# State-space stage: decay exponents from running sums that TensorE spreads over the partitions

## What was changed

Instead of spreading the log decay over the triangle on VectorE and GpSimd, TensorE makes the running sums themselves. `running_sums` multiplies the log decay with the triangle into 8 partitions (one per head) by 256 tokens; `sums_split` rounds them on VectorE and keeps the remainder. For each head, a product with `pick` (ones in the row of that head) copies its sums lcs[l] over all 128 partitions, behind the mask, so that a group is one mask product and two products for each of its two or four heads. The part -lcs[s], which is one number per partition, is made by `sums_by_token` (a transpose of the sums by TensorE), negated by ScalarE, and given to the exponential as its bias. There is therefore one exponential per head and block, 16 for an element. The sums use PSUM columns that the output product uses too, so the output product waits for the split.

```diff
-    m.later, m.ones_r, m.ident_r = (sb(n, [P, P], FP32R) for n in ("later", "ones_r", "ident_r"))
-    m.masked = sb("masked", [P, P], FP32R)
-    m.upto = sb("upto", [P, P])
+    m.upto, m.ones_r, m.ident_r = (sb(n, [P, P], FP32R) for n in ("upto", "ones_r", "ident_r"))
+    m.masked = sb("masked", [P, S], FP32R)
+    m.pick = sb("pick", [P, HEADS, P], FP32R)
...
+    ch.mark(nc.vector.tensor_copy(m.upto[:, :], m.upto32[:, :]))
+    ch.mark(nc.vector.tensor_copy(m.pick[0:HEADS, :, :], k.ident[0:HEADS, 0:HEADS].unsqueeze(2).broadcast_to([HEADS, HEADS, P])))
...
+GROUP_HEADS = ((0, 1), (2, 3), (0, 1, 2, 3), (4, 5), (6, 7), (4, 5, 6, 7))
+GROUP_COLS = tuple(slice(0 if len(heads) == 2 else P, S) for heads in GROUP_HEADS)
...
-        auh, aul = sb("auh", [P, BLK, HEADS, P], FP32R), sb("aul", [P, BLK, HEADS, P], FP32R)
+        csh, csl = sb("csh", [P, S], FP32R), sb("csl", [P, S], FP32R)
+        neg = sb("neg", [P, BLK, HEADS])
...
+        cs_ps, col_ps = misc[0:HEADS, 0:S], d_ps[:, 1, 0:BLK * HEADS]
...
-                def exponents(b, half, kinds):
-                    if half == 0 and 0 in kinds:
-                        pe.wait_ge(q.auh_ready, 2 * b + 2)
-                        pe.wait_ge(q.aul_ready, 2 * b + 2)
-                    over = [P, 4, P]
-                    for kind in kinds:
-                        j = 3 * half + kind
-                        hh = slice(4 * half, 4 * half + 4)
-                        blk, left = ((0, m.later), (1, m.ones_r), (1, m.later))[kind]
+                def running_sums(b):
+
+                    pe.wait_ge(q.a_ready, b + 1)
+                    pe.wait_ge(q.xtok_ready, b)
+                    first, second = cs_ps[:, 0:P], cs_ps[:, P:S]
+                    nc.tensor.matmul(first, ah[:, 0, :], m.upto[:, :], start=True, stop=False)
+                    nc.tensor.matmul(first, al[:, 0, :], m.upto[:, :], start=False, stop=True)
+                    nc.tensor.matmul(second, ah[:, 0, :], m.ones_r[:, :], start=True, stop=False)
+                    nc.tensor.matmul(second, al[:, 0, :], m.ones_r[:, :], start=False, stop=False)
+                    nc.tensor.matmul(second, ah[:, 1, :], m.upto[:, :], start=False, stop=False)
+                    nc.tensor.matmul(second, al[:, 1, :], m.upto[:, :], start=False, stop=True).then_inc(q.cs_psum, 1)
+
+                def sums_by_token(b):
+
+                    pe.wait_ge(q.csl_ready, b + 1)
+                    pe.wait_ge(q.w_ready, 2 + 6 * b)
+                    for t in range(BLK):
+                        out, cols = col_ps[:, t * HEADS:(t + 1) * HEADS], slice(t * P, (t + 1) * P)
+                        nc.tensor.matmul(out, csh[0:HEADS, cols], m.ident_r[0:HEADS, 0:HEADS], start=True, stop=False)
+                        last = nc.tensor.matmul(out, csl[0:HEADS, cols], m.ident_r[0:HEADS, 0:HEADS], start=False, stop=True)
+                    last.then_inc(q.col_psum, 1)
+
+                def exponents(b, groups):
+                    for j in groups:
                         out = d_ps[:, j % 2, :]
+                        if j == 0:
+                            pe.wait_ge(q.csl_ready, b + 1)
+                        if j == 1:
+                            pe.wait_ge(q.neg_ready, b + 1)
                         pe.wait_ge(q.w_ready, 6 * b + j + 1)
-                        nc.tensor.matmul(out, left[:, :], auh[:, blk, hh, :], start=True, stop=False)
-                        nc.tensor.matmul(out, left[:, :], aul[:, blk, hh, :], start=False, stop=False)
-                        if kind == 1:
-                            nc.tensor.matmul(out, m.later[:, :], ah[:, 0, hh].unsqueeze(2).broadcast_to(over), start=False, stop=False)
-                            last = nc.tensor.matmul(out, m.later[:, :], al[:, 0, hh].unsqueeze(2).broadcast_to(over),
-                                                    start=False, stop=True)
-                        else:
-                            last = nc.tensor.matmul(out, m.ident_r[:, :], m.masked[:, :].unsqueeze(1).broadcast_to(over),
-                                                    start=False, stop=True)
+                        heads, wide, cols = GROUP_HEADS[j], GROUP_COLS[j].stop - GROUP_COLS[j].start, GROUP_COLS[j]
+                        by_head = out.rearrange("p (h l) -> p h l", l=wide)
+                        nc.tensor.matmul(by_head, m.ident_r[:, :], m.masked[:, 0:wide].unsqueeze(1).broadcast_to([P, len(heads), wide]),
+                                         start=True, stop=False)
+                        for i, h in enumerate(heads):
+                            here = by_head[:, i, :]
+                            nc.tensor.matmul(here, m.pick[0:HEADS, h, :], csh[0:HEADS, cols], start=False, stop=False)
+                            last = nc.tensor.matmul(here, m.pick[0:HEADS, h, :], csl[0:HEADS, cols], start=False, stop=h == heads[-1])
                         last.then_inc(q.d_psum, 1)
...
                         project_x(b + 1, 1 - u)
+                        running_sums(b + 1)
                         project_bc(b + 1, 1 - u, 0)
                     if mixes:
                         cb_pair(b, u, 1)
                     if gates:
                         pe.wait_ge(q.xtok_ready, b + 1)
+                        if ahead >= 1:
+                            pe.wait_ge(q.csl_ready, b + 2)
                         project_out(b - 1)
                     if ahead >= 1:
                         project_bc(b + 1, 1 - u, 1)
-                        exponents(b + 1, 0, (0, 1, 2))
-                        exponents(b + 1, 1, (0,))
+                        sums_by_token(b + 1)
+                        exponents(b + 1, (0, 1, 2, 3))
                     if mixes:
                         cb_pair(b, u, 2)
                         mix_quad(b, u, 0)
                     if ahead >= 1:
                         project_bc(b + 1, 1 - u, 2)
-                        exponents(b + 1, 1, (1, 2))
+                        exponents(b + 1, (4, 5))
                         project_bc(b + 1, 1 - u, 3)
...
-                def weights(b, u, half, kinds):
+                def token_sums(b):
+                    act.wait_ge(q.col_psum, b + 1)
+                    act.wait_ge(q.w_ready, 2 + 6 * b)
+                    nc.scalar.activation(neg[:, :, :].rearrange("p t h -> p (t h)"), col_ps, ACT.Copy, scale=-1.0).then_inc(q.neg_ready, 1)
+                    act.wait_ge(q.neg_ready, b + 1)
+
+                def weights(b, u, groups):
 
                     act.wait_ge(q.y_psum, 8 * b)
-                    for kind in kinds:
-                        j = 3 * half + kind
+                    for j in groups:
                         act.wait_ge(q.d_psum, 6 * b + j + 1)
-                        bank = d_ps[:, j % 2, :].rearrange("p (h l) -> p h l", l=P)
-                        nc.scalar.activation(w[:, u, 4 * half:4 * half + 4, kind * P:(kind + 1) * P], bank, ACT.Exp).then_inc(q.w_ready, 1)
+                        heads, wide, cols = GROUP_HEADS[j], GROUP_COLS[j].stop - GROUP_COLS[j].start, GROUP_COLS[j]
+                        block = 0 if wide == S else 1
+                        to = slice(block * S, block * S + wide)
+                        for i, h in enumerate(heads):
+                            last = nc.scalar.activation(w[:, u, h, to], d_ps[:, j % 2, i * wide:(i + 1) * wide], ACT.Exp,
+                                                        bias=neg[:, block, h:h + 1])
+                        last.then_inc(q.w_ready, 1)
...
                         bc_hi(b + 1, 1 - u, 1)
-                        weights(b + 1, 1 - u, 0, (0, 1, 2))
-                        weights(b + 1, 1 - u, 1, (0,))
+                        token_sums(b + 1)
+                        weights(b + 1, 1 - u, (0, 1, 2, 3))
                         bc_hi(b + 1, 1 - u, 2)
-                        weights(b + 1, 1 - u, 1, (1, 2))
+                        weights(b + 1, 1 - u, (4, 5))
                         bc_hi(b + 1, 1 - u, 3)
...
                     dve.wait_ge(q.ln_ready, b + 1)
-                    dve.wait_ge(q.d_psum, 6 * b)
+                    dve.wait_ge(q.cs_psum, b)
...
-                def a_upto(b, t):
-
+                def sums_split(b):
+                    dve.wait_ge(q.cs_psum, b + 1)
                     dve.wait_ge(q.d_psum, 6 * b)
-                    nc.vector.tensor_tensor(auh[:, t, :, :], m.upto[:, :].unsqueeze(1).broadcast_to([P, HEADS, P]),
-                                            ah[:, t, :].bitcast(FP32).unsqueeze(2).broadcast_to([P, HEADS, P]), ALU.mult)\
-                        .then_inc(q.auh_ready, 1)
+                    nc.vector.tensor_copy(csh[0:HEADS, :], cs_ps).then_inc(q.csh_ready, 1)
+                    dve.wait_ge(q.csh_ready, b + 1)
+                    nc.vector.tensor_tensor(csl[0:HEADS, :], cs_ps, csh[0:HEADS, :].bitcast(FP32), ALU.subtract).then_inc(q.csl_ready, 1)
...
                         log_decay(b + 1)
-                        a_upto(b + 1, 0)
```

(35 more changed lines are left out.)

## The program it belongs to

```python
proj = rms(hidden, g_in) @ W_in.T            # z, x, B, C and the step input dt_raw
x  = silu(causal_conv(x) + conv_b)
dt = softplus(mean over a head of (dt_raw @ W_dt.T + b_dt))
logA = -dt * exp(A_log)                      # [batch, token, head], all negative
lcs  = cumsum(logA)                          # running sum over tokens
M    = where(l >= s, exp(lcs[l] - lcs[s]), 0)
y    = ((C[l] . B[s]) * M) @ x               # per head, the reference in chunks of 64
y    = (y + x * D) * silu(z)
out  = residual + rms(y, g_out) @ W_out.T
```

## Baseline

| what | value |
|---|---|
| time, median of 3 runs | 1735.51 us (1734.78 to 1739.78) |
| the profiled execution's own time | 1733.61 us |
| span of its profile | 1731.8 us |
| mean granted TensorE clock over the span | 0.82 |
| TensorE matmul (PE), share of the span | 66% |
| VectorE (DVE) | 70% |
| ScalarE (ACT) | 44% |
| GpSimd (POOL) | 49% |

### Profiler output for the unedited kernel

One profiled execution on the slowest core, in us unless ns is written; L12 is line 12 of the kernel. 1 busy time (PEld: TensorE's weight loads), 2 busy tenths in 40 slices (PEclk: granted clock), 3 DMA queues, 4 the chain that ended last, 5 costly groups with the idle time before them and its releaser, 6 DMA issues. The chain is left out here.

```text
span 1731.8 us, 21661 instructions
## 1 busy us (share of the span) xinstructions
PE 1150.4 (66%) x6542; PEld 923.4 (53%) x6542; DVE 1213.0 (70%) x2494; ACT 760.7 (44%) x1588; POOL 843.0 (49%) x734
## 2 busy tenths in 40 slices
PE   3629990177888787876369940367646999956665
PEld 2517880166666666655258830144432888843444
DVE  3746764568778787766437745699846999947994
ACT  2508884365555645534158844233334121213331
POOL 3753663333333333225726652166532989824663
PEclk9999995588788878885579975588958999977887
DMA  5765863000000000001358731000000001110001
GB/s 146 265 244 178 278 219 114 1 1 1 0 0 0 0 0 0 0 1 35 129 178 278 274 123 49 0 1 0 1 8 0 13 15 22 25 25 0 0 1 49
DMA packets 73837, 115.78 MB, mean 67 GB/s; under 512 B 28272, under 2 KB 53472, under 8 KB 66848
## 3 DMA queue, kind: packets, MB, share of 16 engines
q1 hardware_dynamic: 62592, 95.95, 17.3%
q0 software_dynamic: 9088, 18.89, 3.1%
q10 hardware_dynamic: 2080, 0.02, 0.1%
HBM read 77.90 MB, written 36.93 MB: 66 GB/s over the span
## 5 line engine op out<-in xcount | busy, mean ns | idle before, releaser
L869 POOL DMA_INDIRECT moe_z<-moe_arena x156 | 166.3, 1066 | 139.1 <-DVE moe_arena L844 100.1
L671 POOL DMA_INDIRECT moe_xg<-moe_arena,route_idx x128 | 125.8, 983 | 63.6 <-issue 36.6
L836 DVE TENSOR_TENSOR moe_rounded<-moe_arena,moe_rounded 128x512 fp32r<-128x512 f32 (+1 forms) x184 | 112.4, 611 | 59.5 <-ACT moe_arena L803 56.8
L1639 POOL TENSOR_TENSOR ssm_l_aul<-ssm_upto,ssm_l_al 128x1024 fp32r<-128x1024 f32 x32 | 89.3, 2809 | 94.1 <-DVE ssm_l_al L1517 94.1
L2189 POOL TENSOR_TENSOR attn_v<-attn_e,attn_qkvw 128x1024 f32<-128x1024 f32 x64 | 112.4, 1790 | 28.2 <-PE attn_sum L2217 14.2
L1800 PE MATMUL fp_g_ps<-fp_wg,fp_xqt 128*128 128x352 f32 x128 | 72.2, 657 | 67.1 <-DVE fp_h L1925 55.4
L2217 PE MATMUL attn_sum<-attn_v,const_ident 128*128 128x256 f32 x512 | 114.8, 381 | 0.3
L803 ACT ACTIVATE moe_arena<-moe_banks,moe_w 128x512 f32<-128x512 f32 (+1 forms) x184 | 114.6, 625 | 0.0
L2217 PEld LDWEIGHTS attn_sum<-attn_v,const_ident 128*128 128x128 f32 x512 | 95.4, 190 | 15.1 <-POOL attn_v L2189 2.8
L802 ACT ACTIVATE moe_rounded<-moe_banks,moe_w 128x512 fp32r<-128x512 f32 (+1 forms) x138 | 86.4, 626 | 31.9 <-PE moe_banks L753 20.8
L1402 ACT ACTIVATE ssm_l_w<-ssm_l_d 128x512 f32<-128x512 f32 x96 | 57.4, 598 | 79.1 <-PE ssm_l_d L1271 57.4
(11 more groups left out here) (361 smaller groups left out, 3937.3 us busy)
## 6 DMA issues: line engine op xcount, KB each, us to landing
moe_w<-moe_wpack SPq DMA_DIRECT2D x46, 1032.0 KB, 5.5
moe_arena<-moe_xg SPq DMA_DIRECT2D x32, 264.0 KB, 4.9
moe_wpack<-moe_rounded SPq DMA_DIRECT2D x8, 1024.0 KB, 4.8
moe_arena<-moe_z SPq DMA_DIRECT2D x16, 512.0 KB, 3.9
moe_xg<-moe_arena SPq DMA_DIRECT2D x20, 264.0 KB, 5.7
moe_arena<-in_L_ffn_w_dram SPq DMA_DIRECT2D x16, 256.0 KB, 6.0
moe_z<-moe_arena POOLq DMA_INDIRECT x156
moe_xg<-moe_arena,route_idx POOLq DMA_INDIRECT x128
```

Source lines behind the costliest of these rows:

```text
L671: nc.gpsimd.indirect_dma_start(m.xg[:, :], bass.IndirectOffsetOnAxis(ap=idx[:, j, i:i + 1], axis=0), rows[:, j, i, :], None).then_inc(m.sc ...
L836: nc.vector.tensor_tensor(hl[:, i, cols], h[:, i, cols], hh[:, i, cols].bitcast(FP32), ALU.subtract).then_inc(m.hl_ready, 1)
L869: nc.gpsimd.indirect_dma_start(m.z[:, :], bass.IndirectOffsetOnAxis(ap=xb[:, b % XBUFS, i, D:D + 1].bitcast(INT32), axis=0), orow[:, b % O ...
L1639: nc.gpsimd.tensor_tensor(aul[:, t, :, :], m.upto[:, :].unsqueeze(1).broadcast_to([P, HEADS, P]), al[:, t, :].bitcast(FP32).unsqueeze(2).b ...
```

## Measured

Run time went up by 9.6%.

| kernel | median us | runs |
|---|---|---|
| before | 1737.64 | 4 (1734.78 to 1741.05) |
| after | 1906.67 | 4 (1890.42 to 1916.57) |

The ratio is 1.0963, 95% interval 1.0881 to 1.1044: the changed kernel is about 169 us slower. The prediction had 1745 us in a range of 1715 to 1772.

What follows compares the result with a forecast made beforehand. The state-space stage was taken to run at the pace of a round crossing all engines once per batch element. About +0.7 us for each of some 15 rounds, about +10 us, gave 1745 us, range 1715 to 1772.

Steps and rivals of the forecast that it cites:

- 0.8 - 0.3 + 0.3: Per state-space round: exponents start 0.8 us later, fewer columns save 0.3, ScalarE's added exponentials show 0.3; near +0.7 us.
- The relay: State-space round, log decay at 524.31 us to exponents near 531.1: sums, B/C projection, eviction, splits, output product; 0.8 us later.
- The columns of the exponents: TensorE's exponent products in a state-space round: columns fall from 10,240 to 9,216, worth some 0.3 us at the lower clock.
- ScalarE's 16 exponentials: State-space round: 16 exponentials instead of 6, 5.6 us for 3.6, about 0.3 us showing behind the last two groups.
- The other side: State-space round: shorter waits keep the clock up, the round loses 1.2 us or more, about 1716 us; faster 0.34.
- one wait of 2.50 us: State-space round before the change: TensorE waits 2.50 us for GpSimd's product before it starts the exponents.

## Review

### Why the prediction was wrong

**The direction was right, the size was not.** Forecast: 10 us slower (1745 us); measured: 169 us slower (1906.67 for 1737.64 us). The direction is luck as far as the reason goes: the forecast got it from a few tenths of a microsecond for each round in the order of the work, and the loss came from TensorE's clock. (The terms of its sum, 0.8 - 0.3 + 0.3, also add up to 0.8 us for a round, 12 us in all, and not to 0.7.)

**The step that failed: the clock was carried over from the trace of before.** The prediction priced the new work at the clock that the old work had and put a loss of clock at nothing, without a reason; it summed only what moved in the order of the engines, +0.7 us for a round (one batch element). Measured was +11.1 us for a round (26.77 to 37.85 us), while the mean granted clock in the stage fell from 0.82 to 0.58; 26.77 x 0.82 and 37.85 x 0.58 are both near 22. The main cause of the loss is that TensorE runs most of the round at its lower level of 1.2 GHz. Two parts of the change do that, each by itself, as the runs show:

- The products that copy the sums over the partitions use 8 of TensorE's 128 rows. With these products padded with zeros to 128 rows, and nothing else changed, the kernel took 1809.04 us, 98 us less, and the clock came back while they ran. With the waits out of the way instead and 8 rows kept (1813.88 us), the clock was full when they began and fell 1.7 to 4.4 us later, in the midst of products without a break.
- TensorE has two new waits: for the log decay, ahead of the running sums, and for VectorE's split of the sums into rounded part and remainder, ahead of the output product (1.74 and 1.39 us in one round). They take the clock down ahead of the exponents: in the six rounds that came to them at full clock, it fell within 2 us of the end of one of the two. Moving the running sums behind other work and out of the PSUM columns of the output product, with 8 rows kept, took 93 us away; the waits themselves are 31 us long in all (19.2 and 11.8).

With both put right the kernel took 1696.16 us (one run), 43 us less than the kernel before beside it (1739.06), at a clock of 0.95 and 24.2 us a round. So the plan of the change, less work on VectorE and GpSimd, could have paid; the two parts above cost 211 us against it (1906.67 less 1696.16).

**It is the height of the products, not the gaps between products of different height.** A weight load for 8 or 64 rows stood idle behind a product of 128 rows (22.0 and 22.6 us in 350 us of the stage; 0.0 with 128 rows throughout), so the gaps were a rival. Two kernels without the waits part them. With every product of the exponents at 8 rows, and so without these gaps (it leaves out most of the mask and the part -lcs[s]), the clock still fell while they ran (0.67 in the stage, 1786.12 us, one run). With one product in each group at 8 rows, and the gaps kept, it stayed full while they ran (0.88 in the stage, 1741.78 us, one run); that one product still cost 46 us against 128 rows throughout (1696.16 us). Half the height was no help: with 64 rows and the waits kept the kernel took 1920.5 us (one run) at 0.57. How the effect grows between 64 and 128 rows was not tried.

**The relay was sized well.** The relay is the chain from the log decay over the running sums and their split to the output product and the exponents. Forecast was that the output product could start 3.9 us behind the log decay; it started 3.64 us behind it, behind two waits in the places that were named. The exponents were to start 6.8 us behind it and started 8.53 us behind it, since TensorE ran at the lower clock from about 637.5 us on: from the start of the output product to the exponents it took 4.89 us (636.39 to 641.28), against 3.19 us at full clock with the waits gone and 128 rows (559.11 to 562.30).

**The columns of the exponents were mis-sized.** They were to be 9,216 for 10,240 and 0.3 us cheaper. The first four groups took 8.24 us for 5.84, both at the lower level: 2.4 us more at one clock, the largest error of the sum beside the clock itself. A spreading product of 128 columns took 0.21 us there, as long as one of 256, and the change of height added a gap in each group.

**ScalarE's 16 exponentials were sized right**: 5.6 us forecast, and by the timeline four pairs of 0.84 us and two fours of 1.14 us, 5.6 us. They are not the limit; ScalarE waits for TensorE before them.

**The other side.** The strongest case for a gain was that one wait of 2.50 us, split into two shorter ones, would no longer take the clock down. The opposite held: two shorter waits took it down, and the exponents behind them did not bring it back.

### What to carry to other kernels

When work is moved onto TensorE, price its clock and not only its columns: look in the trace at what the engine does before the granted clock falls and rises, and ask what the new products and waits do to that. Here a product of 8 rows took as long as one of 128 rows (0.21 us for 256 columns at the lower clock); where such products fill much of a stretch, padding the operands with zero rows can cost no time and give the clock back, as it did here (98 us). In an engine that works in order, put a product that waits for another engine behind work that is ready, and give its result PSUM columns that nothing else waits for.

### What the runs showed of the hardware that was not expected

- Spreading products of 8 rows did not hold the clock at 2.4 GHz, with PE busy 5.00 of 5.00 us, and those of 64 rows gave a stage clock of 0.57 for 0.58 with 8; the same products padded with zeros to 128 rows did (stage clock 0.67 for 8 rows and 0.95 for 128, both without the two waits).
- A product of 8 rows and 256 columns took 0.21 us at the lower clock, from its start to that of the next, as one of 128 rows did (the projections). The Trainium skill ("TensorE: Matmul & The Clock Gate", "Why this matters for your kernels", on small-K matmuls) says that a single product of 32 rows takes the same time as one of 128; for 8 rows the trace agrees.
- With 128 columns of weights to load, spreading products of 128 columns followed each other no faster than those of 256 (0.21 us at the lower, 0.11 us at the full clock); the running sums, with 8 columns of weights, came every 0.06 us at full clock.
- Behind the mask product of 128 rows a weight load of 8 rows began only after 0.44 us in which no weights were loaded, at the lower clock, and some loads of 128 rows behind products of 8 rows after 0.22 us; with 128 rows throughout there was no such gap (0.0 us in 350 us).
